# An audio tower on one core: the second layer's convolution over time on POOL instead of DVE

**Profiler page.** How to read it: one execution, slowest core, us unless ns; L and a number is a source line. 1 busy time by engine, 2 the same in 40 slices (tenths; PEclk the granted TensorE clock), 3 DMA queues, 4 the chain that set the end, 5 groups by cost and what they waited for, 6 DMA issues and landing times. The chain is left out here.

```text
span 1954.4 us, 25503 instructions
## 1 busy us (share of the span) xinstructions
PE 1506.9 (77%) x8844; PEld 1017.2 (52%) x8844; DVE 1078.5 (55%) x2445; ACT 827.5 (42%) x1770; POOL 349.4 (18%) x382
## 2 busy tenths in 40 slices
PE   0479999999999999918999627778878877736930
PEld 0355555555555555317888515556655555525830
DVE  2355555555555554231323216788888788824768
ACT  0124434443434344302222107787778778702310
POOL 0000010000000000034554310011220222133630
PEclk9889999999999999958999867889889989867975
DMA  8200000000000000004333011233232224007957
GB/s 249 72 1 5 5 17 5 17 5 17 20 2 21 1 17 2 17 16 152 123 121 111 15 31 25 59 73 81 81 95 64 64 70 106 22 18 245 298 187 236
DMA packets 140618, 135.07 MB, mean 69 GB/s; under 512 B 58817, under 2 KB 124806, under 8 KB 138313
## 3 DMA queue, kind: packets, MB, share of 16 engines
q1 hardware_dynamic: 117068, 81.52, 14.6%
q0 software_dynamic: 14928, 40.40, 6.1%
q10 hardware_dynamic: 8496, 11.52, 2.0%
HBM read 78.89 MB, written 62.96 MB: 73 GB/s over the span
## 5 line engine op out<-in xcount | busy, mean ns | idle before, releaser
L804 DVE TENSOR_REDUCE negm<-ps 128x3 f32<-128x1113 f32 x128 | 168.6, 1317 | 184.2 <-PE ps L559 184.2
L704 ACT ACTIVATE pT<-ps 128x384 f32<-128x384 f32 x258 | 117.4, 490 | 225.1 <-PE ps L576 224.6
L1540 ACT ACTIVATE wide<-wide,negm 124x371 bf16<-124x371 bf16 x384 | 208.8, 637 | 3.5 <-DVE negm L1643 3.5
L1530 ACT CAST wide<-ps 124x372 bf16<-124x372 f32 x384 | 156.8, 495 | 45.8 <-PE ps L1375 45.0
L1643 DVE TENSOR_REDUCE negm<-wide 124x3 f32<-124x1113 bf16 x128 | 167.1, 1305 | 3.8 <-ACT wide L1530 3.6
L574 PE MATMUL ps<-wide 99*128 99x384 bf16 x384 | 126.5, 331 | 2.3 <-ACT pT L704 1.7
L1388 PE MATMUL ps<-cb,wide 124*124 124x124 bf16 (+1 forms) x1152 | 106.0, 236 | 17.7 <-DVE qr L1654 11.5
L1388 PEld LDWEIGHTS ps<-cb,wide 124*124 124x124 bf16 (+1 forms) x1152 | 95.3, 149 | 42.3 <-DVE qr L1654 23.9
L473 POOL DMA_INDIRECT slots<-xg,slotu x96 | 95.0, 990 | 96.3 <-DVE slotu L1749 68.5
L556 PE MATMUL ps<-wide 96*128 96x371 bf16 x384 | 105.1, 324 | 6.6 <-DVE negm L804 6.6
L1041 PE MATMUL ps<-wt,big 128*128 128x256 f32 x480 | 105.9, 379 | 0.0
(11 more groups left out here) (311 smaller groups left out, 3052.1 us busy)
## 6 DMA issues: line engine op xcount, KB each, us to landing
wide<-parts SPq DMA_DIRECT2D x23, 640.0 KB, 5.0
wide<-w_expert SPq DMA_DIRECT2D x32, 384.0 KB, 3.9
slots<-cin ACTq DMA_DIRECT2D x1, 8480.0 KB, 39.6
big<-slots SPq DMA_DIRECT2D x32, 265.0 KB, 4.3
parts<-zero SPq DMA_DIRECT2D x32, 256.0 KB
raw<-qkv_flat SPq DMA_DIRECT2D x24, 184.5 KB
halves<-xg SPq DMA_DIRECT2D x8, 512.0 KB
parts<-zero SPq DMA_DIRECT2D x32, 115.0 KB
```

Source lines behind the costliest of these rows:

```text
L704: act.activation(probs0[x % PROBS][:, t, :], ps[:, 3 + c % 2, 0:SP], ACT.Exp, scale=SCALE).then_inc(s_exp, 1)
L804: dve.tensor_reduce(negm[:, :, h], ps[:, 0:3, 0:S], AX, ALU.max, negate=True).then_inc(s_max, 1)
L1530: act.copy(rounded[:, x % 2, j, :], ps[0:HP, SCORED[j], 0:HQ]).then_inc(s_rnd, 1)
L1540: act.activation(probs[:, x % 2, j, 0:S], rounded[:, x % 2, j, 0:S], ACT.Exp, bias=negm[0:HP, j, x % H:x % H + 1], scale=1.0).then_inc(s_e ...
```

**Timings so far.**

| What | Value |
|---|---|
| median of 3 runs | 1961.75 us (1959.65 to 1963.92) |
| the profiled execution | 1956.57 us, span 1954.4 us |
| mean granted clock of TensorE | 0.903 |
| busy over the span: PE, DVE, ACT, POOL | 1506.9, 1078.5, 827.5, 349.4 us |
| 1340 to 1430 us (90 us of the head loop): PE, DVE, ACT, POOL busy | 74.42, 77.53, 73.97, 15.17 us |
| taps on DVE: L1763, L1766 | 16 of 410 ns, 32 of 599 ns (medians) |

**Task.**

```python
xc = jax.lax.conv_general_dilated(xc, conv_w, ...,  # each channel by itself,
         padding=((1, 1), (1, 1)), feature_group_count=d)  # three taps over time
xs = jnp.transpose(xc[..., 0], (0, 2, 1))
xs = xs + xs @ pe_w.T
qkv = (xs @ qkv_w.T).reshape(b, s, 3, d)
...
scores = jnp.einsum('bhqd,bhkd->bhqk', q, k) / scale
attn = jax.nn.softmax(scores, axis=-1)
o = jnp.einsum('bhqk,bhkd->bhqd', attn, v)
return o @ out_w.T
```

**Patch.** The three taps run on POOL as five instructions over both halves of the channels (multiply; multiply and add; multiply and add), with a new tile `tapped` for the products. PE's product with `w_pe` and DVE's addition move from slot 1 to slot 3, behind the transposes of the attention output; `v` moves from slot 3 to 4, `v2` and `qk0` from 4 to 5, `qk1` and `qk2` from 5 to 6, behind the transposes `t0` and `t1`. ACT's copies move with them. POOL dispatches a sequence one step later in its own program, behind the convolution of the next step, the last one at the end as before.

```diff
@@ -238,6 +238,7 @@
         zero = sb("zero", [P, C])
         cin = sb("cin", [P, KC, S + 2])
         cv = sb("cv", [P, KC, SP])
+        tapped = sb("tapped", [P, KC, S])
         qkvb = rc[:, :, :, :].rearrange("p a t n -> p (a t n)").bitcast(BF16)[:, 0:NT * 3 * C].rearrange(
             "p (t s n) -> p t s n", t=NT, s=3)
         raw = sb("raw", [HP, 3, H, NJ * HD], BF16)
@@ -1229,8 +1230,8 @@
             "s_rt", "s_pr", "s_re", "s_th", "s_sw", "s_sT", "s_took", "s_hout", "s_store", "s_slot"))
 
         HEADS_ALL = NB * H
-        USES = (("tr0", 1), ("tr1", 1), ("pe0", 1), ("pe1", 1), ("o0", -1), ("o1", -1), ("o2", -1), ("v", 1),
-                ("v2", 1), ("qk0", 1), ("qk1", 1), ("qk2", 1), ("t0", -1), ("t1", -1), ("p0", -1), ("p1", -1),
+        USES = (("tr0", 1), ("tr1", 1), ("o0", -1), ("o1", -1), ("o2", -1), ("pe0", 1), ("pe1", 1), ("v", 1),
+                ("v2", 1), ("qk0", 1), ("t0", -1), ("t1", -1), ("qk1", 1), ("qk2", 1), ("p0", -1), ("p1", -1),
                 ("x0", -1), ("x1", -1), ("g", -1), ("sg0", -1), ("sg1", -1), ("d0", -1), ("d1", -1),
                 ("cnt", -1), ("st0", 1), ("st1", 1), ("st2", 1), ("st3", 1))
         number = {}
@@ -1428,28 +1429,25 @@
                         pe.wait_ge(s_xn2, NT * (q + 1))
                         for k in range(KC):
                             rows_to_columns(xn, q, f"tr{k}", k)
-                    if slot == 1 and here(q):
-                        pe.wait_ge(s_cv, 3 * KC * (q + 1))
+                    if slot == 2 and here(r):
+                        for j in range(2):
+                            back_to_rows(r, j)
+                    if slot == 3 and here(r):
+                        back_to_rows(r, 2)
+                    if slot == 3 and here(q):
+                        pe.wait_ge(s_cv, 5 * (q + 1))
                         for o in range(KC):
                             n = spare_bank(q, f"pe{o}")
                             for k in range(KC):
                                 mm = pe.matmul(spare(n)[:, 0:SP], w_pe[:, k, o * P:(o + 1) * P], cv[:, k, :],
                                                start=(k == 0), stop=(k == KC - 1))
                             mm.then_inc(s_made, 1)
-                    if slot == 2 and here(r):
-                        for j in range(2):
-                            back_to_rows(r, j)
-                    if slot == 3 and here(r):
-                        back_to_rows(r, 2)
-                    if slot == 3 and here(q):
+                    if slot == 4 and here(q):
                         pe.wait_ge(s_xs, KC * (q + 1))
                         project(q, "v", xsT, w_qkv1, (0, 1), 2 * C, 3 * C)
-                    if slot == 4 and here(q):
+                    if slot == 5 and here(q):
                         project(q, "v2", xsT, w_qkv1, (2,), 2 * C, 3 * C)
                         project(q, "qk0", xsT, w_qkv1, (0,), 0, 2 * C)
-                    if slot == 5 and here(q):
-                        project(q, "qk1", xsT, w_qkv1, (1,), 0, 2 * C)
-                        project(q, "qk2", xsT, w_qkv1, (2,), 0, 2 * C)
                     if slot == 6 and here(r):
                         pe.wait_ge(s_o1, NJ * (r + 1))
                         for k in range(KC):
@@ -1458,6 +1456,9 @@
                                 mm = pe.transpose(spare_bf(n, P, HQ)[:, j * HP:(j + 1) * HP],
                                                   o1[:, j, k * P:(k + 1) * P], ident_b[0:HP, 0:HP])
                             mm.then_inc(s_made, 1)
+                    if slot == 6 and here(q):
+                        project(q, "qk1", xsT, w_qkv1, (1,), 0, 2 * C)
+                        project(q, "qk2", xsT, w_qkv1, (2,), 0, 2 * C)
                     if slot == 7 and here(r):
                         pe.wait_ge(s_tcA, r + 1)
                         pe.wait_ge(s_tcD, r + 1)
@@ -1552,27 +1553,29 @@
                     if slot == 0 and here(q):
                         n = made(q, "tr0")
                         if q:
-                            act.wait_ge(s_cv, 3 * KC * q)
+                            act.wait_ge(s_cv, 5 * q)
                         act.copy(cin[:, 0, 1:S + 1], spare(n)[:, 0:S]).then_inc(s_cinA, 1)
-                    if slot == 3 and here(q):
+                    if slot == 4 and here(q):
                         n = made(q, "v")
                         if q:
                             act.wait_ge(s_q1w, 48 * q)
                         act.copy(qkvb[:, 0:2, 2, :], spare(n).rearrange("p (t c) -> p t c", t=2)
                                  ).then_inc(s_v1c, 1)
-                    if slot == 4 and here(q):
+                    if slot == 5 and here(q):
                         n = made(q, "v2")
                         act.copy(qkvb[:, 2, 2, :], spare(n)[:, 0:C]).then_inc(s_v1c, 1)
-                    if slot in (4, 5) and here(q):
-                        for t in ((0,), (1, 2))[slot - 4]:
-                            n = made(q, f"qk{t}")
-                            act.copy(qkvb[:, t, 0:2, :].rearrange("p s c -> p (s c)"), spare(n)
-                                     ).then_inc(s_q1c, 1)
+                        n = made(q, "qk0")
+                        act.copy(qkvb[:, 0, 0:2, :].rearrange("p s c -> p (s c)"), spare(n)).then_inc(s_q1c, 1)
                     if slot == 6 and here(r):
                         n = made(r, "t0")
                         act.copy(xnT[:, 0, 0:HQ].rearrange("c (p j) -> c j p", j=NJ),
                                  spare_bf(n, P, HQ).rearrange("c (j p) -> c j p", j=NJ)
                                  ).then_inc(s_tcA, 1)
+                    if slot == 6 and here(q):
+                        for t in (1, 2):
+                            n = made(q, f"qk{t}")
+                            act.copy(qkvb[:, t, 0:2, :].rearrange("p s c -> p (s c)"), spare(n)
+                                     ).then_inc(s_q1c, 1)
                     if slot == 9 and here(r):
                         for k in range(KC):
                             n = made(r, f"x{k}")
@@ -1612,6 +1615,27 @@
                     pool.memset(kz, 0.0).then_inc(s_kz, 1)
                 for step in range(-2, NB + 1):
                     n, r = step + 2, step - 1
+                    q = step + 1
+                    if here(q):
+                        pool.wait_ge(s_cinA, q + 1)
+                        pool.wait_ge(s_cinD, q + 1)
+                        if q:
+                            pool.wait_ge(s_xs, KC * q)
+                        both = [P, KC, S]
+                        for tap in range(3):
+                            taps = w_conv[:, :, tap:tap + 1].to_broadcast(both)
+                            if tap:
+                                pool.wait_ge(s_cv, 5 * q + 2 * tap - 1)
+                            pool.tensor_tensor(tapped[:, :, :] if tap else cv[:, :, 0:S], cin[:, :, tap:tap + S], taps,
+                                               ALU.mult).then_inc(s_cv, 1)
+                            if tap:
+                                pool.wait_ge(s_cv, 5 * q + 2 * tap)
+                                pool.tensor_tensor(cv[:, :, 0:S], cv[:, :, 0:S], tapped[:, :, :], ALU.add
+                                                   ).then_inc(s_cv, 1)
+                    if here(r - 1):
+                        pool.wait_ge(s_slots, 16)
+                        pool.wait_ge(s_slot, 4 * r)
+                        dispatch(pool)
                     if here(r):
                         pool.wait_ge(s_mv3, NT * (r + 1))
                         pool.tensor_scalar(vare3[:, :], mv3[:, :, 1], LN_EPS, 1.0, ALU.add, ALU.mult
@@ -1624,9 +1648,8 @@
                                            ).then_inc(s_va2, 1)
                         pool.wait_ge(s_va2, n + 1)
                         pool.tensor_tensor(rstd[:, :], vare[:, :], half, ALU.pow).then_inc(s_rs2, 1)
-                    if here(r):
-                        pool.wait_ge(s_slots, 16)
-                        pool.wait_ge(s_slot, 4 * (r + 1))
+                    if r == NB - 1:
+                        pool.wait_ge(s_slot, 4 * NB)
                         dispatch(pool)
 
             @block.vector
@@ -1753,29 +1776,20 @@
                 def beside(at, q, r, m):
                     if at == 0 and here(q):
                         n = made(q, "tr1")
+                        if q:
+                            dve.wait_ge(s_cv, 5 * q)
                         dve.tensor_copy(cin[:, 1, 1:S + 1], spare(n)[:, 0:S]).then_inc(s_cinD, 1)
-                        dve.wait_ge(s_cinA, q + 1)
-                        dve.wait_ge(s_cinD, q + 1)
-                        for tap in range(3):
-                            for k in range(KC):
-                                src, dst = cin[:, k, tap:tap + S], cv[:, k, 0:S]
-                                if tap == 0:
-                                    dve.tensor_scalar(dst, src, w_conv[:, k, 0:1], None, ALU.mult).then_inc(s_cv, 1)
-                                else:
```

(15 more changed lines are left out.)

**Forecast.** No engine full; waits passed between PE, ACT and DVE and two long chains beside the heads set the step. Terms: about +5 us over seven steps, about +5 once; forecast 1968 us, range 1953 to 1982, without a written sum.

**After the run.** The kernel now needs 0.80% more time.

| Kernel | Median | Ratio to before, 95% interval |
|---|---|---|
| before (beside after) | 1962.39 us (1959.65 to 1964.65) | 1 |
| after | 1978.45 us (1973.3 to 1982.66) | 1.0080, 1.0059 to 1.0101 |

The change makes the kernel slower, by 0.6 to 1.0%, some 16 us.

What follows compares the result with a forecast made beforehand.

Steps and rivals of the forecast that it cites:

- the gain at the start of a step: Slot 1: PE's wait for DVE's taps goes, about 3 us in each of seven steps with heads, 21 us in all.
- how the gain is lost again: Last q/k copy about 4.5 us later, raw late, ACT waits about 4 us: 0 to 1.5 us lost a step, about +5 over seven.
- The convolution of the first sequence: No heads to hide behind: five POOL instructions take 6.5 to 9.5 us against 2.9 us on DVE, about +5 us once.
- The terms as written: About +5 us over the seven steps with heads and about +5 us once for the first sequence's convolution.
- the later dispatch: POOL's dispatch, moved later, still ends before slot 8.

**Why the prediction was right in direction and range, and wrong in its account of gain and loss.**

The forecast was 1968 us within 1953 to 1982 us, slower; measured were 1978.45 us, 0.8% slower (interval 0.6 to 1.0%). The direction and the range held. The size was 16 us and not 6, and two steps of the reasoning failed: the gain at the start of a step was not there, and the loss was put at the wrong place. The direction came out right by luck in part: about 5 us were forecast over the seven steps with heads as the rest of a gain of 21 us, and measured were 11.7 us with hardly any gain behind them.

**Main cause.** The change moves the products `qk1` and `qk2` from slot 5 into slot 6, behind the transposes `t0` and `t1`, whose PSUM banks they need. PE must wait there for ACT's copy of `t0`, which ACT reaches only after its exponentials, and then runs 3.7 us of products ahead of the next head's transposes. From one head's maximum on DVE to the next this slot took 7.5 us instead of 3.1, while slot 5, freed of the products, became shorter by less. The move alone, made in the old kernel with the convolution left on DVE, made it 1.25% slower (1.0 to 1.5%), a step at full clock 69.4 us instead of 66.9. Putting the two products ahead of the transposes in the changed kernel, and nothing else, brought its ratio from 1.0080 to 1.0028 and its normal step at full clock from 68.9 to 67.3 us. The other large part is the convolution of the first sequence, 6.4 us once.

**A step that failed: the gain at the start of a step, forecast as 3 us.** The forecast said that the change takes PE's wait of 3.08 us for the taps out of slot 1 and wins about 3 us in each of seven steps. The wait moved to slot 3 with the products and hardly shrank: in steps that begin alike it was 3.08 us and is 2.34 us, or 1.05 to 1.71 us and is 1.05 to 1.33 us. The heads are 3.0 us ahead at the fourth of sixteen, with the products with `w_pe` still to come, and 0.9 us ahead behind them. By slot 6 they are 2.7 us ahead, but the move of `qk1` and `qk2` out of slot 5 alone gives 2.3 us by that point. Over a whole step at full clock that move costs 2.5 us and the whole change 2.0 us, so if the two add up all the rest of the change is worth some 0.5 us a step. In the new slots POOL's taps are 1.6 us a step better than DVE's, once the clock is taken out of the 72.2 us that a step took with all taps back on DVE.

**A second step that failed: how the gain is lost again.** The forecast said that the late return of q, k and v from HBM would make ACT stand still for 4 us in slot 12, and that this would cost 0 to 1.5 us a step; the meeting of transposes and products in slot 6 appeared only as what delays that copy. ACT did wait, 2.5 to 3 us. With a semaphore that let ACT go on after the reads of q alone, the wait was gone and a normal step at full clock was 68.9 us as without it: DVE's routing work ends later than the reads. The loss had already been made in slot 6, directly on the heads, where the step goes from 2.7 us ahead to 1.8 behind, and ends 2.0 us longer.

**The convolution of the first sequence, forecast as about +5 us, once.** Right. The products with `w_pe` started 10.4 us behind the first transposes instead of 5.1, the step without heads grew from 51.6 to 58.0 us, and with that one convolution back on DVE it was 52.2 us and the ratio 1.0047. POOL's instructions took 1.42 us (three multiplications) and 1.76 us (two additions), inside the 1.3 to 1.9 us estimated from a fill. The Trainium skill says under "GPSIMD Engine Reference", section 3.1, that an addition of two fp32 tiles runs at about 2.6 cycles of 1.2 GHz an element on this engine; for 742 elements that gives an estimate of 1.6 us. By the profile's row an addition took 1.76 us, so the measurement is near it and a little above.

**The sum.** The terms as written came to about +10 us, yet 1968 us is +6; the terms should have been trusted. The loop's own measured sum, with the steps numbered by the sequence that they prepare, is 6.4 us in step 0 (the one without heads), 2.7 us in step 1, 8.1 us in steps 2 to 5 and 0.4 us in step 6, together 17.5 us unrounded, and 0.6 us more in step 7.

**What was not foreseen: the second step and the clock.** Step 1, which prepares the second sequence, has heads but no sequence to finish, so nothing hides the reads from HBM: ACT and DVE both stood still for them, ACT for 6.79 us instead of 4.60, and the step lost 2.7 us. With ACT waiting for the reads of q alone it took 62.8 us instead of 67.2, but 2.8 us of these 4.4 had come earlier in the step from the clock (the products with `w_pe` took 2.85 us instead of 5.49), and 1.6 us from the shorter wait. Step 6 lost only 0.4 us because before's step had been hit by the clock there and after's was not.

**Dispatch.** The forecast that the later dispatch still ends in time held: its last scatter was issued at 1425.94, and POOL then waited 8.42 us for DVE's statistics, until 1435.33.

**What to carry to other kernels.**

When work is shifted by whole slots to give a slow engine more time, look at each slot that it lands in, not only at the one that it leaves, and compare two kernels where both have done the same work: a step that is ahead because it has put work off has won nothing. In the slot that it lands in, two pieces that share a small ring of PSUM banks become a chain through the engine that empties them. Put into such a slot first the piece whose bank is already free. A wait is worth removing only if it is the last to end; here 2.6 us of ACT's waiting hid wholly behind DVE, and removing it changed nothing in a normal step. A prologue without other work pays the full price of a slower engine, so it can keep the faster one.

**What the runs showed of the hardware that was not expected.**

The same step comes in two lengths in the same program, 1.6 to 1.7 us apart, by whether the granted clock fell once in it: 66.9 and 68.6 us before, 67.3 and 69.0 us with the two products of slot 6 put first, 68.9 and 70.6 us after. In all of these steps PE waits, and in some the granted clock is lower when it starts again. The windows over the products with `w_pe` in two steps of before (columns: stretch, its length, busy us of PE, PEld, DVE, ACT, POOL, granted clock, DMA share, GB/s), behind waits of 3.08 and 3.07 us:

```profile
1387.30:1392.30 5.00, 3.60 (x19) 2.42 (x20) 4.74 (x9) 0.56 (x2) 3.97 (x4) 1.00 0.45 157
1454.20:1459.20 5.00, 3.62 (x6) 2.06 (x7) 4.27 (x8) 0.00 (x0) 3.96 (x4) 0.66 0.49 168
```

At 1.00 the eight products took 2.85 us, at 0.66 they took 4.54 us. The Trainium skill describes this under "TensorE: Matmul & The Clock Gate", section "What's actually happening": the array falls to 1.2 GHz after an idle stretch. The rows agree that it falls behind a wait, and also show that equal waits are followed by either clock, here 1.00 once and 0.66 once. What the fall costs varies with how much of the products it covers: 1.7 us here (4.54 against 2.85 us), 2.6 us for the same products beside the heads of the first sequence (5.49 us), and 1.7 or 2.9 us for the two products of slot 6 (5.40 or 6.58 against 3.70 us). So a step of one kernel must be compared with a step of the other in which the clock did the same; the 3.3 us between the kernel with the taps on DVE and the one with them on POOL, both in the new slots, were half clock.

POOL's taps and DVE's work ran side by side for some 8 us a step and neither grew: POOL's additions took 1745 to 1772 ns, from the step without heads to the full ones, and DVE's maximum kept its mean. The Trainium skill warns under "SBUF — State Buffer", section "Who interferes with whom", that a DVE instruction with two inputs in SBUF contends with a POOL instruction that reads SBUF. These rows do not test it: beside the taps of the step that starts at 1400.94 DVE ran copies, reciprocals and products out of PSUM, and the maxima, which have one input.
